# Exchanging buffer slots of one output chunk and one input chunk in a two-layer convolution kernel, with the order of copies and statistics that goes with it

**Profile.** One profiled execution on the slowest core, in us unless ns is written; L12 is line 12 of the kernel. 1 busy time (PEld: TensorE's weight loads), 2 busy tenths in 40 slices (PEclk: granted clock), 3 DMA queues, 4 the chain that ended last, 5 costly groups with the idle time before them and its releaser, 6 DMA issues.

```text
span 414.2 us, 10246 instructions; the slowest of 8 cores (408.5 to 414.2 us)
## 1 busy us (share of the span) xinstructions
PE 366.6 (89%) x4223; PEld 298.4 (72%) x4223; DVE 260.7 (63%) x591; ACT 224.3 (54%) x344; POOL 148.4 (36%) x102
## 2 busy tenths in 40 slices
PE   0898899977999799899999799899999999858865
PEld 0754688866788588778788588777788788647854
DVE  6756899765159478977239387978145243686632
ACT  3444878577926506566936506566927426497100
POOL 1023339016852505425842504525855323200000
PEclk9999999998999999999999899999999999996998
DMA  7999000214489782794699772794692949779997
GB/s 215 302 346 318 28 0 2 57 44 129 124 207 263 210 259 62 254 272 134 217 226 242 228 230 71 239 273 131 234 217 73 282 113 283 189 209 214 280 343 287
DMA packets 35024, 80.87 MB, mean 195 GB/s; under 512 B 4929, under 2 KB 21314, under 8 KB 31394
## 3 DMA queue, kind: packets, MB, share of 16 engines
q1 hardware_dynamic: 34978, 80.22, 67.1%
HBM read 21.94 MB, written 18.87 MB: 99 GB/s over the span
## 4 chain that ended last, share of the span: by engine, by line
PE 34%; SPq 11%; DVE 8%; ACT 6%; issue 6%; POOL 5%; DMA 5%; ACTq 0%; DVEq 0%
PE pcd L1377 14%; SPq L342 7%; PE pab L1259 5%; PE pab L1261 4%; PE pab L1260 4%; SPq L319 4%; DMA vv<-hl 4%; POOL hl L465 3%; POOL xs L482 3%; ACT big L522 3%; ACT hl L535 2%; DVE big L1047 2%; PE pcd L1259 2%; DVE big L1059 1%; PE pcd L1261 1%
## 5 line engine op out<-in xcount | busy, mean ns | idle before, releaser
L1377 PE MATMUL pcd<-vv,k_h 64*64 64x288 f16 x1792 | 89.7, 292 | 4.3 <-issue 3.1
L465 POOL TENSOR_TENSOR hl<-big,hl 128x1152 f16<-128x1152 f32 x24 | 55.4, 2313 | 104.9 <-ACT hl L535 104.4
L482 POOL TENSOR_TENSOR xs<-big,xs 128x480 fp32r<-128x480 f32 (+1 forms) x60 | 70.0, 1191 | 51.5 <-ACT xs L553 51.5
L1059 DVE SCALAR_TENSOR_TENSOR big<-pcd,kout,big 128x576 f32<-128x576 f32 x64 | 51.9, 812 | 40.0 <-PE pcd L1377 39.8
L1259 PE MATMUL pab<-fh,dynh 128*128 128x480 f32 (+1 forms) x180 | 71.4, 397 | 2.0 <-DVE fl L1030 1.7
L1377 PE MATMUL pcd<-vv,k_l 64*64 64x288 f16 x896 | 70.6, 291 | 2.1 <-issue 2.1
L1261 PE MATMUL pab<-fh,dynl 128*128 128x480 f32 (+1 forms) x180 | 69.6, 387 | 0.0
L1260 PE MATMUL pab<-fl,dynh 128*128 128x480 f32 (+1 forms) x180 | 69.5, 386 | 0.0
L522 ACT ACTIVATE big<-big,b_t,s_t 128x1152 f32<-128x1152 f32 x32 | 42.8, 1338 | 40.8 <-DMA big<-big 32.2
L1377 PEld LDWEIGHTS pcd<-vv,k_h 64*64 64x64 f16 x1792 | 53.6, 107 | 15.2 <-issue 10.4
L1047 DVE SCALAR_TENSOR_TENSOR big<-pcd,cols,big 128x480 f32<-128x480 f32 (+1 forms) x80 | 51.3, 696 | 13.4 <-PE pcd L1261 13.4
(11 more groups left out here) (158 smaller groups left out, 522.9 us busy)
## 6 DMA issues: line engine op xcount, KB each, us to landing
big<-big SPq DMA_DIRECT2D x128, 144.0 KB, 3.4
out<-big SPq DMA_DIRECT2D x15, 1152.0 KB, 7.2
vv<-hl SPq DMA_DIRECT2D x104, 156.5 KB, 4.7
big<-x SPq DMA_DIRECT2D x12, 1152.0 KB, 10.2
big<-x SPq DMA_DIRECT2D x8, 576.0 KB, 9.6
big<-kw SPq DMA_DIRECT2D x1, 2048.0 KB, 30.1
fh_half<-fl_half SPq DMA_DIRECT2D x8, 156.5 KB, 3.1
xs_half<-hl SPq DMA_DIRECT2D x8, 156.5 KB, 4.5
```

The lines of the kernel that those rows point to most:

```text
L465: pool.tensor_tensor(hl_data(n, c, g, 1), x_planes(n, c, g).rearrange("p (q a w) -> p q a w", q=2, w=HW), hl_data(n, c, g, 0), ALU.subtrac ...
L482: pool.tensor_tensor(xs_natural(1, n, i), by_plane(x_tile(n, c, t)), f32(xs_natural(0, n, i)), ALU.subtract).then_inc(xs_lo, 1)
L1059: vec.scalar_tensor_tensor(out=dst, in0=acc, scalar=kout[:, 2:3], in1=dst, op0=ALU.mult, op1=ALU.add).then_inc(out_done, 1)
L1377: ins = pe.matmul(acc, w_[64 * h:64 * h + 64, p, tap, :], v[64 * h:64 * h + 64, j, low, rows, kc:kc + HW], start=tap == 0 and term == 0, s ...
```

**Starting point.**

| what | value |
|---|---|
| time before | 419.54 us, median of 2 runs (415.65 and 423.42) |
| the profiled execution | 415.9 us, its span on the slowest core 414.2 us |
| spans of the 8 cores | 408.5 to 414.2 us |
| TensorE matmul busy (share of the span) | 366.6 us (89%) |
| VectorE busy | 260.7 us (63%) |
| ScalarE busy | 224.3 us (54%) |
| GpSimd busy | 148.4 us (36%) |
| DMA queue of the kernel | 67.1% of 16 engines, 195 GB/s mean |
| load of a chunk of x, 1152 KB, issue to landing | 10.2 us |
| store of a chunk, 1152 KB, issue to landing | 7.2 us |

**Task.**

```python
# layer 0: x [32, 512, 48, 48]
v = group_norm(x)                                  # 32 groups
f = relu(Wc @ v + bc)                              # 1x1, 512 -> 128 channels
g_kern = relu(mean(v) @ Wc.T + bc) * Wkk + bkk     # 3x3 kernel from the mean of v
sk = relu(Wc @ max_over_3x3_cells(v) + bc)         # 3x3 kernel from maxima of v
dynW = relu(Wck @ stack(g_kern, sk) + bck)         # per image, 128 x 128 x 3 x 3
x = x + Wf @ (conv3x3(f, dynW) + b_ad) + bf        # 128 -> 512 channels
# layer 1: grouped 3x3 convolution, 32 groups of 16 channels
x = x + conv3x3_grouped(group_norm(x), kernels)
```

**Modification.** Slots are now listed in tables. The accumulator t of chunk 3 takes a slot of the x image that was just consumed, and chunk 1 of x of every second image takes the slot that the accumulator of chunk 0 leaves. So the wait for the store of chunk 0 moves from `copy_t(n-1, 3)` to `load_x(n+1, 1)`. The queue's order follows: t of chunk 3 and V of chunk 2 go ahead of the store, and the load of x chunk 1 behind it. On GpSimd the remainders of x of tile 4 go ahead of `low_half` of chunk 2. On ScalarE the conversions of chunk 3 and the first three roundings of the next image move ahead of `y_high`. On VectorE the moments of x chunk 1 go late, those of chunk 3 go ahead of `residual(n, 3)`, and the maxima of chunks 2, 1 and 3 go behind it.

```diff
+X_HOME = [[0, 1, 2, 3], [4, 5, 6, 7], [0, 8, 2, 3], [4, 9, 6, 7]]
+T_HOME = [[8, 9, 10, 1], [9, 10, 1, 5], [10, 1, 5, 8], [0, 10, 2, 3]]
 def x_at(n, c):
-            return big[:, 4 * (n % 2) + c, :]
+            return big[:, X_HOME[n][c], :]
 def t_at(n, c):
-            return big[:, c if n == N - 1 else 8 + (Q * n + c) % T_SLOTS, :]
+            return big[:, T_HOME[n][c], :]
 def load_x(n, c):
                 if c < Q - 1:
-                    if n >= 2:
+                    if n >= 2 and c == 1:
+                        sp.wait_ge(stored[0], (n - 1) * 16)
+                    elif n >= 2:
                         sp.wait_ge(hl_lo, 2 * ((n - 2) * Q + c + 1))
 def copy_t(n, c, m):
+                elif m == 0 and n == N - 1 and c == 1:
+                    sp.wait_ge(stored[0], n * 16)
                 elif m == 0 and n == N - 1:
                     sp.wait_ge(hl_lo, 2 * ((n - 1) * Q + c + 1))
+                elif m == 0 and c == Q - 1:
+                    sp.wait_ge(hl_lo, 2 * (n * Q + 1 + 1))
                 elif m == 0:
-                    before = Q * n + c - T_SLOTS
-                    sp.wait_ge(stored[before % Q], (before // Q + 1) * 16)
+                    sp.wait_ge(stored[c + 1], n * 16)
 # sync, step(n)
                 copy_v(n - 1, 1, 0)
                 copy_v(n - 1, 1, 1)
-                if more:
-                    load_x(n + 1, 1)
-                    load_x(n + 1, 2)
-                copy_v(n - 1, 2, 0)
-                store(n - 1, 0)
-                copy_v(n - 1, 2, 1)
                 copy_t(n - 1, 3, 0)
                 copy_t(n - 1, 3, 1)
-                if more:
+                copy_v(n - 1, 2, 0)
+                if more:
+                    load_x(n + 1, 2)
+                copy_v(n - 1, 2, 1)
+                store(n - 1, 0)
+                if more:
+                    load_x(n + 1, 1)
                     load_x(n + 1, 3)
                     sp.wait_ge(x_in[(n + 1) % 2][3], ((n + 1) // 2 + 1) * 16)
                     store(n - 1, 1)
 # gpsimd, step(n)
+                x_low(n, range(16, 20))
                 low_half(n - 1, 2, 0)
                 low_half(n - 1, 2, 1)
-                x_low(n, range(16, 20))
                 low_half(n - 1, 3, 0)
 # scalar, step(n)
                 f_high(n, 4)
+                converted(n - 1, 3, 0)
                 y_high(n, 2)
-                converted(n - 1, 3, 0)
+                converted(n - 1, 3, 1)
+                if more:
+                    x_high(n + 1, (0, 1, 2))
                 y_high(n, 3)
-                converted(n - 1, 3, 1)
-                if more:
-                    x_high(n + 1, (0, 1, 2))
 # vector, step(n)
                 y_low(n, 1)
-                if more:
-                    maxima(n + 1, 0, (1, 2))
                 output(n - 1, 3)
                 residual(n, 1)
                 if more:
-                    moments(n + 1, 1)
+                    maxima(n + 1, 0, (1, 2))
                 f_low(n, 4)
                 y_low(n, 2)
                 output(n - 1, 4)
                 output(n - 1, 5)
                 if more:
-                    maxima(n + 1, 1)
+                    moments(n + 1, 2, FIRST_HALF)
                 residual(n, 2)
                 if more:
-                    moments(n + 1, 2, FIRST_HALF)
+                    moments(n + 1, 2, SECOND_HALF)
                 output(n - 1, 6)
                 if more:
-                    moments(n + 1, 2, SECOND_HALF)
+                    moments(n + 1, 1, FIRST_HALF)
                 output(n - 1, 7)
                 if more:
-                    maxima(n + 1, 2, (0, 1))
+                    moments(n + 1, 1, SECOND_HALF)
+                    moments(n + 1, 3, FIRST_HALF)
                 y_low(n, 3)
                 if more:
                     output(n - 1, 8)
-                    maxima(n + 1, 2, (2,))
+                    moments(n + 1, 3, SECOND_HALF)
                     output(n - 1, 9)
                 residual(n, 3)
                 if more:
-                    moments(n + 1, 3)
                     prep_means(n + 1)
+                    maxima(n + 1, 2, (0, 1))
                     output(n - 1, 10)
-                    maxima(n + 1, 3, (0,))
+                    maxima(n + 1, 2, (2,))
                     prepare(n + 1)
-                    maxima(n + 1, 3, (1,))
+                    maxima(n + 1, 1, (0, 1))
                 y_low(n, 4)
                 if more:
-                    maxima(n + 1, 3, (2,))
+                    maxima(n + 1, 1, (2,))
                     for k in range(4):
                         prep_scaled(n + 1, k)
+                    maxima(n + 1, 3, (0,))
                     output(n - 1, 11)
+                    maxima(n + 1, 3, (1, 2))
                     for k in range(4, 6):
                         prep_scaled(n + 1, k)
                     centred(n + 1)
```

More of the change, by code:

```diff
@@ L371, in step @@
                 copy_v(n - 1, 1, 1)
+                copy_t(n - 1, 3, 0)
+                copy_t(n - 1, 3, 1)
+                copy_v(n - 1, 2, 0)
[3 more added lines that the diff above has]
+                store(n - 1, 0)
                 if more:
                     load_x(n + 1, 1)
-                    load_x(n + 1, 2)
-                copy_v(n - 1, 2, 0)
-                store(n - 1, 0)
-                copy_v(n - 1, 2, 1)
-                copy_t(n - 1, 3, 0)
-                copy_t(n - 1, 3, 1)
-                if more:
                     load_x(n + 1, 3)
@@ L388, in step @@
                 else:
-                    for c in range(Q - 1):
-                        copy_t(n, c, 0)
+                    copy_t(n, 0, 0)
+                    copy_t(n, 1, 0)
+                    copy_t(n, 2, 0)
                     store(n - 1, 1)
@@ L733, in step @@
                 f_high(n, 4)
+                converted(n - 1, 3, 0)
                 y_high(n, 2)
-                converted(n - 1, 3, 0)
-                y_high(n, 3)
                 converted(n - 1, 3, 1)
@@ L739, in step @@
                     x_high(n + 1, (0, 1, 2))
+                y_high(n, 3)
                 if more:
```

**Forecast.** TensorE was taken as close to its limit in steps 1 and 2 (busy 87.2 of 93 us). About -5.5 us won and +3.5 us lost gave net about -2 us from the profiled 415.9 us: 414 us, range 407 to 420.5 us.

**Effect.** The edit cost 1.9% of the run time.

The changed kernel takes 424.04 us (median of 11 runs; 417.92 us before, 10 runs). The ratio is 1.0186, with a 95% interval of 1.0156 to 1.0215. The forecast was 414 us with a range up to 420.5 us, so both its direction and its range missed. Medians here include some executions in which the cores of one die ran at a lower clock; the ratios leave these out, so the ratios are what to compare.

The account below looks back on a forecast made before the run.

Parts of the forecast that it names:

- Gain, sized at 5.5 us: Ahead of part a of tile 4, steps 1 and 2: TensorE's wait for GpSimd's remainders goes, with the clock dip, about -5.5 us.
- Loss, sized at 3.5 us for two steps: From residual 3 to the next image's first tile: about +2.5 us of VectorE, 1.5 to 2 us on the path.
- the 1 us of idle time: TensorE idle from 262 to 265 us, read as waiting for VectorE's gapless work between residual 3 and the next image.
- The strongest way to a slower time: Load of x chunk 1 starts after the store; TensorE stalls some 3 us in each of two steps, about 421 us.
- Given nothing for the earlier copy of t of chunk 3: Copy no longer waits 9.5 us for the store; ScalarE's wait vanishes, but nothing on TensorE waited for it: no gain.

**Why the prediction was wrong.**

The main cause of the measured 1.9%: the change puts four bands of VectorE's maxima behind the low half of y of tile 4 (`y_low`, VectorE's step between TensorE's parts b and c of the last tile), where one stood. TensorE then waits for VectorE at the end of steps 1 and 2, and its clock falls there. With one band behind `y_low` again (and the maxima of chunk 2 taken ahead of residual 3), all else as changed, the kernel took 414.21 us, 0.9911 of the kernel before (0.9874 to 0.9948), where the changed kernel is at 1.0186. Taking only the maxima of chunk 2 ahead left it at 1.0144. These two kernels have the same six bands between residual 3 and the next image's first tile and differ only in how many of them stand behind `y_low`, one or four, so it is that place that decided. The reverse holds too: with the maxima of chunk 1 moved late in the kernel before, so that three bands stood behind `y_low`, and its slots and loads as they were, the ratio was 1.018.

- **Gain, sized at 5.5 us, from TensorE's waits for remainders of x on GpSimd: the waits went, but the reason given was half of it.** The forecast read one core, where TensorE waited 4.3 us in two steps for these remainders. Of the eight cores before, three show 2.0 to 4.4 us of this and the others 0.4 to 1.0 us, but all eight wait 2.5 to 5.3 us for the moments. GpSimd's new order alone turned the one wait into the other (2.5 to 5.2 us for the moments on core 0); that kernel took 415.84 us in one execution, beside 417.27 to 418.54 us of the kernel before. In the changed kernel both waits are gone. It has the moments of chunk 3 ahead of residual 3, which the forecast saw but priced only as 2.86 us less work; no run moved them alone.
- **Loss, sized at 3.5 us for two steps, from VectorE's work behind residual 3: this is the step that failed.** It was taken from the amount of that work (+2.5 us), with 1.5 to 2 us a step of it on the path. The idle time was nearly that: in step 2 on the slowest core TensorE stands 0.4, 1.9 and 1.5 us in that stretch, against 1.2 and 0.5 us in step 2 on the slowest core before, 2.1 us more. What was left out is the clock. After the wait of 1.9 us and during that of 1.5 us it fell from 2.4 to 1.2 GHz (granted clock 0.73 from 275 to 279 us and 0.53 from 279 to 284 us). The work from the kernel inputs to the next pair of the grouped convolution, 4.8 us at full clock before, took 7.4 us, 2.6 us more. Together that is 4.7 us in this step, not 1.75. The forecast had counted the clock on the side of the gain, and not here.
- **The measure was wrong too.** Work behind residual 3 is not work on the path. When 2.66 us of it was taken away there, most became idle time of VectorE (1.68 us, waiting for TensorE ahead of output 10), and on that kernel's slowest core TensorE still waited 1.9 and 1.3 us. For what lies behind `y_low` TensorE waits, as `y_low` itself comes only after TensorE's part b of tile 4. That chain, from `y_low` to the next image's weights, takes 4.3 us with one band behind `y_low`, 6.0 us with three and 6.9 us with four. And the 1 us of idle time by which the forecast saw TensorE wait in this stretch was the wait for the moments, which the change takes away.
- **The clock is shown by itself.** With useless products in the two gaps the granted clock held at 1.00 there, the work from the kernel inputs on took 4.9 us on every core, and the ratio fell from 1.0186 to 1.0068, 420.02 us: 1.2%, some 5 us for two steps. The Trainium skill (TensorE: Matmul & The Clock Gate, Terms) puts the penalty of a reduced clock at the time spent in it times the share of pulses lost. By that rule the rise of the dies' median clock, from 0.962 and 0.966 to 0.980 and 0.983, is worth about 7 us over 420 us, as an estimate; the measured 5 us agree in direction and are less.
- **The strongest way to a slower time, priced at 421 us, was the late load of x chunk 1.** It came about in part: the load starts after the store, the chunk lands at 253.5 us in step 2, and in step 1 two of eight cores lose 2.1 and 2.4 us, and the clock behind it. But the kernel at 0.9911 has this late load as well, so it is not the main cause. As these two cores are the slowest of the changed kernel (422.0 and 420.6 us, the others 412.6 to 420.1 us), a part of the 1.9% is probably its; that is not shown. With the chunk's first readers moved behind other work the ratio was 1.0148, and the stall turned up in TensorE's part c; its exact price stays open.
- **Given nothing for the earlier copy of t of chunk 3:** no run tested this by itself. The 9.5 us that it was said to wait for the store were counted from the store's start; for 4.7 us of them the queue issued copies of V.

**What to carry to other kernels.**

When work is moved on an engine that feeds TensorE, don't add it up over a long stretch: find the last thing that the engine receives from TensorE, and count what stands between that and what TensorE waits for next. Price each new wait of TensorE with the clock that may fall behind it, on the losing side as on the gaining one. And read a wait on all cores before a gain is built on it: where one wait goes, look at which comes last next.

**What was not expected of the hardware.**

In the changed kernel the clock fell to half on all eight cores at the end of both steps, around waits of 1.9 and 0.5 to 1.5 us that lay 1.3 to 2.3 us apart: on the slowest core during the second wait of step 2 (after 276 us), on three others by the end of the first wait of step 2. Useless products in these gaps prevented it, at a gain of 1.2% for two steps. The length of one wait does not tell what follows. In the kernel before, waits of 1.76 us in step 1 and 1.95 us in step 2 on core 0 had different ends: the clock stayed at 1.00 behind the first and fell to 0.50 behind the second. Waits of 2.81 and 2.53 us on core 2 left it at 1.00, and one of 1.81 us on core 3 ended at 0.50.
